# Routing, norm and row scatters of two expert layers done group by group inside the stages before them

**Profiler page.** How to read it: one execution, slowest core, us unless ns; L and a number is a source line. 1 busy time by engine, 2 the same in 40 slices (tenths; PEclk the granted TensorE clock), 3 DMA queues, 4 the chain that set the end, 5 groups by cost and what they waited for, 6 DMA issues and landing times. The chain is left out here.

```text
span 1915.6 us, 35501 instructions
## 1 busy us (share of the span) xinstructions
PE 1392.9 (73%) x9628; PEld 759.7 (40%) x9628; DVE 1400.0 (73%) x2964; ACT 950.5 (50%) x1734; POOL 766.5 (40%) x1162
## 2 busy tenths in 40 slices
PE   6496999999999999999463573999053305829991
PEld 2295233333333333332342553777021204627771
DVE  6402999999999999996376672777359976818774
ACT  3200688888888888888111231666031102416661
POOL 3401444444444444442132173456204320744653
PEclk8698799999999999999655596999577655959996
DMA  7973233333333333332323122775540130326765
GB/s 137 189 176 83 78 98 96 92 99 96 93 99 93 94 100 94 93 100 77 84 77 105 58 71 67 214 228 178 147 134 22 33 94 19 104 62 200 222 200 142
DMA packets 346738, 213.03 MB, mean 111 GB/s; under 512 B 125901, under 2 KB 304338, under 8 KB 346608
## 3 DMA queue, kind: packets, MB, share of 16 engines
q1 hardware_dynamic: 282464, 166.93, 32.1%
q0 software_dynamic: 35200, 33.94, 6.2%
q10 hardware_dynamic: 28992, 11.22, 2.5%
HBM read 142.30 MB, written 72.81 MB: 112 GB/s over the span
## 5 line engine op out<-in xcount | busy, mean ns | idle before, releaser
L765 DVE TENSOR_REDUCE at_qmax<-at_ps_s 128x1 f32<-128x512 f32 x1024 | 628.8, 681 | 40.1 <-PE at_ps_s L814 38.7
L741 ACT ACTIVATE at_probs<-at_ps_st 128x512 f32<-128x512 f32 x1024 | 572.7, 598 | 119.8 <-PE at_ps_st L829 110.0
L814 PE MATMUL at_ps_s<-at_ka,at_qa 56*128 56x512 bf16 x1024 | 346.7, 393 | 25.8 <-DMA at_ka<-s_k 16.2
L829 PE MATMUL at_ps_st<-at_qa,at_ka 59*128 59x512 bf16 x1024 | 336.0, 385 | 8.1 <-ACT at_probs L741 5.3
L835 PE MATMUL at_ps_o<-at_probs,at_va 128*9 128x256 f32 x4096 | 317.7, 382 | 7.9 <-issue 7.1
L1369 ACT ACTIVATE f_h<-f_psH,f_bias 128x512 f32<-128x512 f32 x248 | 170.8, 689 | 290.0 <-PE f_psH L1549 287.7
L1327 POOL DMA_INDIRECT s_ys<-f_yt,f_slot_id x184 | 187.7, 1020 | 179.1 <-ACT f_yt L1360 134.1
L1496 DVE CAST f_hh<-f_h 128x512 fp32r<-128x512 f32 x248 | 112.9, 455 | 143.5 <-ACT f_h L1369 143.1
L1319 POOL DMA_INDIRECT s_xs<-f_f,f_pos x128 | 128.4, 1003 | 169.9 <-issue 96.8
L1498 DVE TENSOR_TENSOR f_hl<-f_h,f_hh 128x512 fp32r<-128x512 f32 x248 | 176.0, 709 | 8.6
L688 POOL DMA_DIRECT2D at_ka<-s_k x256 | 145.6, 570 | 50.9 <-PE at_ps_st L829 31.9
(11 more groups left out here) (232 smaller groups left out, 2096.5 us busy)
## 6 DMA issues: line engine op xcount, KB each, us to landing
f_wt<-s_wsp SPq DMA_DIRECT2D x96, 512.0 KB, 4.4
s_xs<-at_blank SPq DMA_DIRECT2D x64, 262.0 KB, 3.3
at_qa<-s_q SPq DMA_DIRECT2D x128, 96.0 KB
at_ka<-s_k POOLq DMA_DIRECT2D x256, 48.0 KB, 2.5
f_xt<-s_xs SPq DMA_DIRECT2D x46, 262.0 KB, 4.5
s_wsp<-at_wsplit SPq DMA_DIRECT2D x64, 144.0 KB, 2.3
rb_window<-s_table SPq DMA_DIRECT2D x16, 516.0 KB, 4.3
at_wraw<-in_Wraw SPq DMA_DIRECT2D x64, 72.0 KB, 2.0
```

Source lines behind the costliest of these rows:

```text
L741: act.activation(probs[:, j // 2, ds(j % 2, 512)], ps_st[:, slot(p, j), :], ACT.Exp).then_inc(exp_done, 1)
L765: dve.tensor_reduce(qmax[:, b % 2, u // 2, u % 2:u % 2 + 1], ps_s[:, slot(b, u), :], AX_X, ALU.max).then_inc(max_done, 1)
L814: pe.matmul(ps_s[:, slot(b, u), :], qa[rows, b, ds(u // 2, P)], ka[rows, b, ds(u % 2, 512)], start=True, stop=True).then_inc(s_done, 1)
L829: pe.matmul(ps_st[:, slot(b, j), :], ka[rows, b, ds(j // 2, P)], qa[rows, b, ds(j % 2, 512)], start=True, stop=True).then_inc(st_done, 1)
```

**Starting point.**

| what | value |
|---|---|
| median of three runs | 1918.35 us (1916.3 to 1920.32) |
| the profiled execution | 1917.22 us, span 1915.6 us |
| busy over the span | TensorE 1392.9 us (73%), VectorE 1400.0 us (73%), ScalarE 950.5 us (50%), GpSimd 766.5 us (40%) |
| encoder stage | about 917 to 1036 us, some 12.3 us from one group's store to the next |
| first expert stage | about 1036 to 1383 us: scatters issued from 1091 to 1174, routed outputs scattered from 1207 to 1357 |
| norm stage, then recurrence | about 1385 to 1409, and 1411 to 1562 us, some 33 us from one batch to the next |
| second expert stage | about 1566 to 1916 us |

**Reference program.**

```python
x = x + encoder(layernorm(x), ...)
x = x + ffn(layernorm(x), ...)
x = x + wkv(layernorm(x), ...)
x = x + ffn(layernorm(x), ...)

def encoder(x, ...):
    ...                                   # attention with a position bias
    att_block = layer_normalize(att_out @ Wo.T + bo + x)
    ff = (att_block @ W1.T + b1) @ W2.T + b2
    return layer_normalize(ff + att_block)

def ffn(x, ...):
    shared = gelu(x @ Wfc_s + bfc_s) @ Wproj_s + bproj_s
    topk_p, topk_i = top_k(softmax(x @ Wr), 2)
    gate = scatter(topk_p / sum(topk_p), topk_i)
    routed = sum(gate[:, e] * (gelu(x @ Wfc[e] + bfc[e]) @ Wproj[e] + bproj[e]) for e in range(8))
    return shared + routed

def wkv(x, ...):                          # k, v, r are matmuls of x mixed with x shifted by one token
    out_t = (e1 * aa + e2 * v_t) / (e1 * bb + e2); aa, bb, pp = step(aa, bb, pp, k_t, v_t)
    return (sigmoid(r) * out) @ Wo.T
```

**Change tried.** The normed rows, the residual rows and the turned rows of all tokens stay on chip from the encoder to the end. The encoder's loop becomes a pipeline of eleven rounds: in round k it does the first norm of group k, the second norm of group k-1, the layer norm, turn and logits of group k-2, and chooses and ranks the experts of group k-3. The statistics of the three norms share their small operations, the scaling moves from VectorE to ScalarE, and the two biases are added by matmuls with one row of weights. Each expert has a fixed area for 4096 rows, so a row's place is known from a running count, and GpSimd scatters a group as soon as it is ranked; the last group (in the second layer the last two) is scattered in the expert stage. The recurrence does the same for the second layer, one batch behind, and its four products move from GpSimd to VectorE. The expert stage keeps a short plan of which tile reads which area; its first use also does the layer norm and the turn for the recurrence while it adds the outputs, and the norm stage is gone. The memory of scattered rows is twice as large, and is filled with blanks as before. The gates come from the difference of the two top logits.

```diff
-NREG = 32
+NSRC = NE * TOK // TS
 NPICK = TOK
+LATE = ((NGRP - 1,), (NGRP - 2, NGRP - 1))
...
+class Kept:
+    def __init__(self, nc, ctx):
+        sc = Scope(nc, ctx, "kp")
+        self.x = sc.sb("x", [P, NGRP, GT, D])
+        self.f = sc.sb("f", [P, NGRP, GT, ROW])
+        self.fT = sc.sb("fT", [P, BATCH, SEQ + 1])
+        self.top = sc.sb("top", [P, NT, 8])
+        self.index = sc.sb("index", [P, NT, 8], U32)
+        self.carry = sc.sb("carry", [P, 2, NE], BF16)
+        self.pos = sc.sb("pos", [P, 2, NT], U32)
...
+    def sample(self, dve, k, first, x):
+        for t in range(GT):
+            dve.bn_stats(self.stats[:, k % 2, first + t, :], x[:, t, :]).then_inc(self.bn_done, 1)
+        self.seen += GT
...
+    def deviation(self, act, k, parts):
+        act.wait_ge(self.steps, self.STEPS * k + 6)
+        for lo, hi, eps in parts:
+            last = act.activation(self.std[:, k % 2, lo:hi], self.var[:, k % 2, lo:hi], ACT.Sqrt,
+                                  bias=self.eps[:, :] if eps else 0.0)
+        last.then_inc(self.std_done, 1)
+    def scales(self, dve, k, lo, hi, frees):
+        p = k % 2
+        dve.wait_ge(self.std_done, k + 1)
+        for sem, value in frees:
+            at_least(dve, sem, value)
+        dve.reciprocal(self.rstd[:, p, lo:hi], self.std[:, p, lo:hi]).then_inc(self.steps, 1)
+        dve.wait_ge(self.steps, self.STEPS * (k + 1))
+        dve.scalar_tensor_tensor(out=self.shift[:, p, lo:hi], in0=self.mean[:, p, lo:hi], scalar=-1.0,
+                                 in1=self.rstd[:, p, lo:hi], op0=ALU.mult, op1=ALU.mult).then_inc(self.shift_done, 1)
+    def apply(self, act, k, first, x, dst, done):
+        act.wait_ge(self.shift_done, k + 1)
+        for t in range(GT):
+            c = first + t
+            last = act.activation(dst[:, t, :], x[:, t, :], ACT.Identity, scale=self.rstd[:, k % 2, c:c + 1],
+                                  bias=self.shift[:, k % 2, c:c + 1])
+        last.then_inc(done, 1)
...
+    def choose(self, dve, unit):
+        kept, p, nb = self.kept, unit % 2, self.blocks
+        first = unit * nb
+        index = kept.index[:, first:first + nb]
+        dve.wait_ge(self.lg_done, unit + 1)
+        for t in range(nb):
+            dve.max(kept.top[:, first + t, :], self.lg[:, p, t, :]).then_inc(self.route_steps, 1)
+        self.n_steps += nb
+        dve.wait_ge(self.route_steps, self.n_steps)
+        for t in range(nb):
+            dve.max_index(index[:, t, :], kept.top[:, first + t, :], self.lg[:, p, t, :]).then_inc(self.route_steps, 1)
+        self.n_steps += nb
+        dve.wait_ge(self.route_steps, self.n_steps)
+        self.link(dve, dve.tensor_copy(self.idx[:, p], index[:, :, 0:2].rearrange("q t j -> q j t")))
+        for j in range(2):
+            last = dve.tensor_tensor(self.mask[:, p, j], kept.iota[:, :].unsqueeze(1).to_broadcast([P, nb, NE]),
+                                     self.idx[:, p, j].unsqueeze(2).to_broadcast([P, nb, NE]), ALU.is_equal)
+        self.link(dve, last)
+        at_least(dve, self.rank_mm, unit - 1)
+        dve.tensor_tensor(self.both[:, p], self.mask[:, p, 0], self.mask[:, p, 1], ALU.add).then_inc(self.both_done, 1)
+        for g in range(nb // GT):
+            dve.tensor_copy(kept.f[:, first // GT + g, :, D + 2], self.idx[:, p, 0, ds(g, GT)]).then_inc(self.tags_done, 1)
+        dve.wait_ge(self.both_done, unit + 1)
+        self.link(dve, dve.tensor_reduce(self.count[:, p], self.both[:, p].rearrange("q t e -> q e t"), AX_X, ALU.add))
+        at_least(dve, self.rank_mm, unit)
+        dve.wait_ge(self.carry_done, unit + 1)
+        dve.tensor_tensor(kept.carry[:, 1 - p], kept.carry[:, p], self.count[:, p], ALU.add).then_inc(self.carry_done, 1)
...
+    def rank(self, pe, unit):
+        kept, p, nb = self.kept, unit % 2, self.blocks
+        pe.wait_ge(self.both_done, unit + 1)
+        pe.wait_ge(self.carry_done, unit + 1)
+        at_least(pe, self.picked, unit)
+        both = self.both[:, p]
+        pe.matmul(self.psR[:, :, :].rearrange("q t e -> q (t e)"), kept.upper[:, :], both.rearrange("q t e -> q (t e)"),
+                  start=True, stop=False)
+        for t in range(nb - 1):
+            pe.matmul(self.psR[:, t + 1:], kept.ones[:, :], both[:, t].unsqueeze(1).to_broadcast([P, nb - 1 - t, NE]),
+                      start=False, stop=False)
+        pe.matmul(self.psR[:, :, :], kept.ones[:, :], kept.carry[:, p].unsqueeze(1).to_broadcast([P, nb, NE]),
+                  start=False, stop=True).then_inc(self.rank_mm, 1)
+    def place(self, dve, unit):
+        kept, p, nb = self.kept, unit % 2, self.blocks
+        dve.wait_ge(self.rank_mm, unit + 1)
+        for j in range(2):
+            last = dve.tensor_tensor(self.pick[:, p, j], self.mask[:, p, j], self.psR[:, :, :], ALU.mult)
+        last.then_inc(self.picked, 1)
+        dve.wait_ge(self.picked, unit + 1)
+        self.link(dve, dve.tensor_reduce(self.posf[:, p], self.pick[:, p], AX_X, ALU.add))
+        dve.scalar_tensor_tensor(out=kept.pos[:, :, ds(unit, nb)], in0=self.idx[:, p], scalar=float(TOK),
+                                 in1=self.posf[:, p], op0=ALU.mult, op1=ALU.add).then_inc(self.pos_done, 1)
+    def scatter(self, pool, n):
+        unit = n * GT // self.blocks
+        pool.wait_ge(self.f_done, n + 1)
+        pool.wait_ge(self.tags_done, n + 1)
+        pool.wait_ge(self.pos_done, unit + 1)
+        for t in range(GT):
+            for j in range(2):
+                pool.indirect_dma_start(
+                    self.xs, bass.IndirectOffsetOnAxis(ap=self.kept.pos[:, j, n * GT + t:n * GT + t + 1], axis=0),
+                    self.kept.f[:, n, t, :], None, bounds_check=NSRC * TS - 1, oob_is_err=False,
+                ).then_inc(self.scattered, 16)
...
+            for n in range(NGRP - 1):
+                front.scatter(pool, n)
...
+            for k in range(NGRP + 3):
+                a, b, c, r = k, k - 1, k - 2, k - 3
+                lo, hi = lanes_of(k)
+                if 0 <= c < NGRP:
+                    dve.wait_ge(enc_done, c + 1)
+                    dve.wait_ge(x_in[c], 16)
+                    dve.tensor_tensor(kept.x[:, c], enc[:, c % 2], kept.x[:, c], ALU.add).then_inc(x1_done, 1)
+                    dve.wait_ge(x1_done, c + 1)
+                    lanes.sample(dve, k, 2 * GT, kept.x[:, c])
+                if a < NGRP:
+                    dve.wait_ge(o_mm, a + 1)
+                    dve.wait_ge(xn_in[a % 3], 16 * (a // 3 + 1))
+                    at_least(dve, blk_done, a - 1)
+                    dve.tensor_tensor(y1[:, a % 2], psO[:, :].rearrange("q (t d) -> q t d", t=GT), xn[:, a % 3],
+                                      ALU.add).then_inc(y1_done, 1)
+                    dve.wait_ge(y1_done, a + 1)
+                    lanes.sample(dve, k, 0, y1[:, a % 2])
+                if 0 <= r:
+                    front.choose(dve, r)
+                if 0 <= b < NGRP:
+                    dve.wait_ge(f_mm, b + 1)
+                    at_least(dve, enc_done, b - 1)
+                    dve.tensor_tensor(y2[:, b % 2], psB[:, :].rearrange("q (t d) -> q t d", t=GT), blk[:, b % 2],
+                                      ALU.add).then_inc(y2_done, 1)
+                    dve.wait_ge(y2_done, b + 1)
+                    lanes.sample(dve, k, GT, y2[:, b % 2])
+                if c < NGRP:
+                    lanes.moments(dve, k, lo, hi)
+                    lanes.scales(dve, k, lo, hi, [(blk_done, a - 1), (enc_done, b - 1), (front.f_done, c - 1)])
+                if 0 <= r:
+                    front.place(dve, r)
...
+            for k in range(NGRP + 3):
+                a, c, r = k, k - 2, k - 3
+                if a + 1 < NGRP:
+                    turn_att(a + 1)
+                if 0 <= r:
+                    front.rank(pe, r)
+                if a < NGRP:
+                    pe.wait_ge(blk_done, a + 1)
+                    at_least(pe, blkT_done, a)
+                    for t in range(GT):
+                        last = pe.transpose(psT[:, ds(t, P)], blk[:, a % 2, t, :], kept.ident[:, :])
+                    last.then_inc(T2, 1)
+                if 0 <= c < NGRP:
+                    front.turn_rows(pe, c)
+                if a < NGRP:
+                    pe.wait_ge(blkT_done, a + 1)
+                    at_least(pe, uT_done, a)
+                    pe.matmul(psU[:, :], w1[:, :], blkT[:, a % 2], start=True, stop=True).then_inc(u_mm, 1)
+                if 0 <= c < NGRP:
+                    front.logits(pe, c)
+                if a < NGRP:
+                    pe.wait_ge(uT_done, a + 1)
+                    at_least(pe, y2_done, a)
+                    pe.matmul(psB[:, :], one[:, :], rows[:, 1], start=True, stop=False)
+                    for t in range(GT):
+                        last = pe.matmul(psB[:, ds(t, P)], uT[:, a % 2, ds(t, P)], w2[:, :], start=False, stop=(t == GT - 1))
+                    last.then_inc(f_mm, 1)
+                if a + 1 < NGRP:
```

(187 more changed lines are left out.)

669 lines of the change are left out of this document (307 added, 362 removed).

**Outcome.** Run time went down by 3.4%.

The changed kernel takes 1854.37 us (median of four runs, 1848.26 to 1856.71). Beside it the kernel before took 1918.28 (1916.3 to 1920.32). The ratio is 0.9662, 95% interval 0.9635 to 0.9689: 64 us less. The profiled execution of after took 1848.26 us, with a span of 1846.2.

What follows compares the result with a forecast made beforehand. No engine is full where the change acts: TensorE waits for one serial chain, and VectorE bounds the recurrence. The terms sum as 1918 - 190 - 5 + 85 + 45 = about 1850 us, range 1805 to 1890.

Steps and rivals of the forecast that it cites:

- What the change removes: Expert layers: TensorE's waits for scattered rows, norm and masks (155.7 us), with logit and rank matmuls and hand-over, 190 us less.
- What the encoder gets: Encoder: a group took 12.3 us; rounds of 20 us in a serial chain and 25 us to drain, +85 us.
- What the recurrence gets: Recurrence: about 4 us a batch given back, 12 us added, a last tail of 23 us, +45 us in all.
- The part given back: Recurrence: four multiplications move from GpSimd to VectorE, whose operations then run faster, about 4 us a batch less.
- The one product of the forecast's reasoning: Recurrence: VectorE operations beside GpSimd took 3.24 us where 1.19 us would do.
- 12 added: Recurrence: statistics, routing and waits for logits add 12 us.
- a tail of 23: Recurrence: a last tail of 23 us, counted in the +45 us.
- store and reload between the layers: Between the two layers: store and reload give 5 us more.
- The way to the other side: Encoder rounds take 25 us and scatters slow VectorE throughout, both stages giving back everything: 1930 us; slower overall had chance 0.08.

**Why the prediction was right.**

Forecast were 1850 us and faster, from the waits that the change removes less what the encoder and the recurrence would take; 1854.37 was measured.

**The main cause: scatters that ran while TensorE waited now run beneath other work.** Before, each expert layer issued its 64 row scatters after routing everything, and the first routed tile waited for all of them: 84.3 us of TensorE in two layers. Now 8 and 16 of them are left for the expert stage, under the shared expert, and that wait is gone. With all scatters put back into the expert stages, and norm and routing still done early, the kernel took 1920.83 us, as much as before the change (1917.67). So the early norm and routing, without the early scatters, gain nothing in this kernel: what they take out of the expert stages (53 to 55 us a layer), the encoder, the recurrence and attention give back.

**What the change removes: estimated 190 us, measured 192.** From the start of an expert stage to its first routed output took 171.8 and 173.4 us before, 76.6 and 76.3 after. The scatters are 42 us of this in each layer: with them put back, the stretch from a stage's first scatter to its first output took 117.7 and 117.4 us, where the changed kernel takes 75.9 and 75.6. The other 53 to 55 us a layer are norm, routing and hand-over.

**What the encoder gets: estimated +85 us, measured +79.5.** The estimate was 20 us a round; four rounds in the stage's middle took 19.7, 19.7, 22.4 and 20.1. It came from a serial chain: the next group's first norm waits for the projection, which stands behind two bias matmuls and both feed-forward matmuls. That is so: with the projection moved to the round's beginning, a round took 16.9 us, the encoder 170.1 instead of 197.2, the kernel 1818.65. The wait for the projection was an order in the program, and not part of the work moved. It is not the whole of the added time: 16.9 us are still 4.6 more than the 12.3 before the change, and some 8 us more are the wait for the hosted scatters at the stage's end (below).

**What the recurrence gets: estimated +45 us, measured +41.3.** The part given back was right in size: a batch without routing went from 33.1 to 28.9 us. The one product of the forecast's reasoning (3.24 us beside GpSimd, now 1.22) is a quarter of that account. In the first batch before, a scan (4.43 us, now 2.28) and two more operations beside GpSimd (3.25 each, now 1.21) were about 2 us longer each, and VectorE waited 2.2 us for a product of GpSimd: 8.4 us that are gone. The four products that came over start 1.1 us behind one another, 4.5 us together. The Trainium skill ("SBUF — State Buffer", section "SBUF: two separate sides") says that a VectorE operation with two SBUF inputs and a GpSimd operation that reads SBUF lock each other out of a shared port pair. The trace of before agrees: GpSimd began a product of 3.23 us at 1475.57; the VectorE product begun ahead of it (1475.41) took 1.19 us, and the next one, begun during it (1476.64), 3.25. Batches with routing took 44.6 and 46.2 us, and a part of that was again order: with the logits copied before the next batch's keys they took 40.1 and 40.6, and the kernel 1842.84. Inside the term two misses cancel: routing added 15.7 and 17.3 us to a batch where 12 were estimated, and the last batch with its tail grew by 22 us where the forecast's terms (4 given back, 12 added, a tail of 23) make 31.

**What the sum lacked: attention, +14.6 us.** No term stood for it. The profile of after has it at its largest: in three further executions with the same attention the encoder's first load came 10 to 14 us later than before. Two scratch areas instead of one mean 130 blank writes of 262 KB where 64 were made, all during attention. TensorE's waits there for loaded queries and keys grew from 2.4 us to 9.7 + 2.5, the last output was copied 10.5 us later, and the last pair of blank writes held the encoder's start by some 4 us more. With the second area filled during the encoder the kernel took 1839.76 us, 14.6 less, of which the profiled executions show 12.7 in attention; its last output was back at 912.33 us (912.36 before the change). The Trainium skill ("DMA: Bandwidth & Descriptors", section "Issuing engines are not separate DMA queues") says that transfers share the same 16 DMA engines whichever engine starts them. The key loads, which GpSimd issues while SyncE issues the blanks, agree: their median time from issue to landing (the 48 KB loads) went from 2.5 to 3.4 us, 2.9 in the three other executions with all the blanks, and was 2.5 again with the second area filled later, and TensorE waits 2.5 us for them now, where before only the very first of them was in its list. The query loads share SyncE's queue with the blanks, so for them engine and queue are not told apart.

**The term that was too small: store and reload between the layers.** Estimated -5 us; from the first output scatter of layer 1 to the recurrence's first scan measured -11.8 (217.0 us before, 205.2 after, and 206.4 to 207.1 in the four other kernels); no run tested this by itself. Against the sum, in the profiled executions, the misses are +14.6 in attention, -7 here, -6 in the encoder, -4 in the recurrence, -2 in what was removed and -1 at the end. They nearly cancel: that the total came out within 5 us, closer than its terms, is luck. The mechanism and the two large terms were right.

**The way to the other side that did not come.** The forecast named a case in which nothing is gained: encoder rounds of 25 us and scatters that slow VectorE. The rounds stayed under 23 us. In the recurrence scans took 2.28 to 2.33 us and products 1.22 with and without scatters beside them; there it was the scatters that took longer. What the hosted scatters (those issued in the encoder and the recurrence) did cost was a wait at the end of both host stages, since the expert stage starts only after the last hosted group of them: VectorE stood idle 8.0 us at the encoder's end and 5.9 at the recurrence's, and 0.3 at each in the kernel with the scatters put back.

**What to carry to other kernels.**

Work moved under another stage gains the wait that it hid, less what the host's serial chain grows by; here hiding the scatters was all of the net gain, and the rest was paid back to within some 3 us (1920.83 against 1917.67). That it came out so even is chance: three things in what was paid back, two orders of calls and a filling of memory, could be taken out one by one for 36, 12 and 15 us. No run has them together. Price the host stage by its round, from one group's start to the next, and look in each engine's program, which runs in its written order, for a step that others wait for and that stands behind steps less urgent: the two such moves of one call are the 36 and 12 us. Then list what the change needs elsewhere (a second scratch area to fill, a barrier that now waits for hosted transfers), since no diff of the changed loop shows it.

**What the runs showed of the hardware.**

**The same instructions, at two clock levels.** The later rounds of the encoder of after, counted from one residual sum of VectorE (`kp_x`) to the next, come in two lengths, about 20 and 22.4 us. TensorE alone in two of them (us, busy time, granted clock, DMA share, GB/s):

```profile
1013.52:1033.21 19.69, 11.60 (x46) 0.63 0.34 111
1033.21:1055.63 22.42, 14.36 (x53) 0.56 0.07 22
```

The matmuls at the turn from one round to the next, in the timeline of TensorE, first as the short round begins and then as the long one does (start us, duration):

```profile
1012.37 1.12 PE L1320 MATMUL en_psB<-en_rows,en_one 1*128 1x512 f32 x2
1013.42 1.16 PE L1322 MATMUL en_psB<-en_w,en_uT 128*128 128x128 f32 x8
1014.50 1.24 PE L1287 MATMUL en_psO<-en_rows,en_one 1*128 1x512 f32 x2
1015.67 2.08 PE L1289 MATMUL en_psO<-en_wo,en_attT 128*128 128x128 f32 x8
...
1032.36 2.07 PE L1320 MATMUL en_psB<-en_rows,en_one 1*128 1x512 f32 x2
1034.36 2.08 PE L1322 MATMUL en_psB<-en_w,en_uT 128*128 128x128 f32 x8
```

The bias pair at 1012.37 takes 1.12 us at 2.4 GHz (granted clock 1.00 from there to 1014.50), the one at 1032.36 takes 2.07 at 1.2 (0.50 from there to 1038.37). Which of the rounds are short differs between executions: in the profiled execution of the kernel in which the logits are copied first, whose encoder is the same, five rounds took 22.7, 22.7, 19.7, 22.7 and 22.7 us and the stage 206.2 instead of 197.2. So an effect of some 10 us in a later stage is read from that stage and from several runs, and not from one total.

**One row costs what 128 cost.** In the lines above, a group's bias matmul (one row of weights, 512 columns) takes 2.07 us at 1.2 GHz, and the matmuls of 128 rows behind it, with as many columns in all, 2.08.

**Scatters and VectorE lengthen each other.** An indirect scatter of GpSimd takes 0.98 us at its shortest, and one follows the other in 1.28. Beside the recurrence's scans and products (GpSimd in after, start us, duration):

```profile
1485.87 2.07 POOL L1126 DMA_INDIRECT s_xs<-kp_f,kp_pos  x1 [86.28 <-DVE kp_pos L1115]
1488.24 1.08 POOL L1126 DMA_INDIRECT s_xs<-kp_f,kp_pos  x1 [0.30 <-issue]
1489.63 2.02 POOL L1126 DMA_INDIRECT s_xs<-kp_f,kp_pos  x1 [0.30 <-issue]
1491.96 0.98 POOL L1126 DMA_INDIRECT s_xs<-kp_f,kp_pos  x1 [0.30 <-issue]
```

The scan at 1484.87 kept its 2.29 us. Sixteen scatters kept GpSimd busy 23.0 us there, against some 16 in the expert stage (64 in 64.4 us in the kernel with the scatters put back). It is not VectorE's being busy that does it: beside the reciprocal of 6.55 us begun at 1511.16, with one input, the two scatters took 0.99 and 0.98 us, and the long ones (1.83 to 2.15) stand beside operations with two inputs of 128x1024. In the expert stage it goes the other way: from 1134 to 1177 us of the kernel with the scatters put back most scatters kept their 0.98 us (a few took 1.22), and VectorE's casts of 128x512 beside them took 0.58 us, which take 0.42 in after, where no scatters run. That the two wait for each other fits both; which part of a scatter or of an operation is held, no run shows.
